# A decoder layer: the key bias as two rows of the scores' stack, a fixed diagonal mask, and the values' products at the end of the head's work

### What is the reference?

```python
qkv = jnp.einsum('bsd,od->bso', x, w_qkv) + b_qkv
scores = jnp.einsum('bqhd,bkhd->bhqk', q, k) * scale
alibi = slopes[:, None] * jnp.arange(1 - S, 1)[None, :]      # per head and key
scores = scores + alibi[None, :, None, :]
scores = jnp.where(causal, scores, -1e9)
out = jnp.einsum('bhqk,bkhd->bqhd', softmax(scores), v)
```

### What was edited?

The bias (slope times position, in two halves) becomes two more rows of the stack, at 96 and 97, against rows of ones in the query's part; both kinds of scores get it from the product. The rows are computed once for all 32 heads, stored to a table in device memory, and SyncE loads the two rows of each unit from it behind the unit's stack transfers of heads 0 to 2. VectorE adds a fixed tile, zero but for the diagonal mask, `exp_bias` and `m_shift` are gone, and two of the exponentials of a head become one. On TensorE the values' products move from behind the next head's scores to the end of the step's work on the head whose halves they use. VectorE does the third part of the scores before the query's low half, and the late splits for the last steps all go to GpSimd. At the start, four input loads and two weight loads are issued ahead of the transfers of the far rows.

```diff
+        sp.wait_ge(rows_done, 7)
+        for unit_par in range(2):
+            for n in range(2):
...
+                sp.dma_start(stack[ROWS:P, unit_par, n, :, :].bitcast(fp32), far_rows).then_inc(stack_ready, 16)
+        sp.wait_ge(bias_rows_done, 2)
+        sp.wait_ge(stack_ready, 64)
+        for half in (HI, LO):
+            row = BIAS_ROW + half
+            sp.dma_start(stack[row:row + 1, 0, 1, :, :].bitcast(fp32), bias_rows[half][0:HG]).then_inc(bias_in, 16)
+        for half in (HI, LO):
+            sp.dma_start(dram["bias_rows"][:, half, :, :], bias_rows[half]).then_inc(bias_rows_stored, 16)
...
             if has(s, 0):
                 wait(sp, qk_done, s * 2 + 2)
-                for j in range(HG - 1):
+                for j in range(HG if isinstance(s, int) and s == 0 else HG - 1):
                     stack_head(s, par, j)
+                if not (isinstance(s, int) and s == 0):
+                    wait(sp, t_scored, (s - 1) * HG * 3)
+                    sp.dma_start(stack[BIAS_ROW:BIAS_ROW + 2, par, 1, :, :].bitcast(fp32),
+                                 dram["bias_rows"][bass.ds(s % NG, 1), :, :, :].rearrange("a n j t -> (a n) j t")
+                                 ).then_inc(bias_in, 16)
@@ gpsimd: make_bias is gone; late splits in every head
-                if j == 2 and isinstance(s, int) and s in LATE_SPLITS:
+                if isinstance(s, int) and s in LATE_SPLITS:
@@ scalar
-            for i in TURNED[k]:
-                lo, width = KEYS_AT[i], T - P * i
-                last = nc.scalar.activation(prob_t[:, slot, lo:lo + width], t_score[k][:, lo - first:lo - first + width],
-                                            ACT.Exp, bias=exp_bias[:, bass.ds(h + i * HEADS, 1)], scale=scale)
-            last.then_inc(exp_done, 1)
+            lo, width = KEYS_AT[TURNED[k][0]], sum(T - P * i for i in TURNED[k])
+            nc.scalar.activation(prob_t[:, slot, lo:lo + width], t_score[k][:, 0:width], ACT.Exp,
+                                 bias=exp_up[:, 0:1], scale=scale).then_inc(exp_done, 1)
@@ vector
-                dve.wait_ge(bias_done, h + 1)
...
-                    in1=bias_tile[:, j % 2, T - width:T], scale=1.0, scalar=MASKED,
+                    in1=diagonal[:, T - width:T], scale=1.0, scalar=MASKED,
...
+                if scores:
+                    bias_scores(h, j, 2, (s - 1) * 2 + j // 2)
                 if j == 1 and has(s, 0):
                     qk_lo(s, par, Q)
-                if scores:
-                    bias_scores(h, j, 2, (s - 1) * 2 + j // 2)
...
-                if isinstance(s, int) and s in LATE_SPLITS and j == 3:
-                    for n in LATE_SPLITS[s][j]:
-                        dve.wait_ge(x_done, n)
-                        split_x(n)
@@ tensor
-                                        stack[0:ROWS, unit_par, 0, j, P * i:P * i + P],
-                                        stack[0:ROWS, unit_par, 1, j, 0:width], start=True, stop=True)
+                                        stack[0:TOP_ROW, unit_par, 0, j, P * i:P * i + P],
+                                        stack[0:TOP_ROW, unit_par, 1, j, 0:width], start=True, stop=True)
...
                     pe.wait_ge(stacked[j], s * 48)
+                    if j == 0:
+                        pe.wait_ge(bias_in, 16 * (s + 1))
+                    if opening and j == 0:
+                        pe.wait_ge(stack_ready, 64)
                     score_piece(h, j, 1 - par, 0)
                     score_piece(h, j, 1 - par, 1)
-                if has(s, -2 if j else -3):
-                    values((s - 2) * HG + j - 1, (j - 1) % HG, par if j else 1 - par, s)
...
                     turned_piece(t, (j - 3) % HG, unit_par, 2)
                 project_next(d)
+                if has(s, -2):
+                    values((s - 2) * HG + j, j, par, s)
```

More of the change, by code:

```diff
@@ L58 @@
 ROWS = 3 * HD
+BIAS_ROW, TOP_ROW, FAR_ROW = ROWS, ROWS + 2, ROWS + 4
 STRETCH, FAR = 20, -1e30
@@ L121, in attention @@
     att = sb("att", [P, TB, HG, HD], fp32)
-    exp_bias = sb("exp_bias", [P, TB * HEADS], fp32)
+    exp_up = sb("exp_up", [P, 1], fp32)
     top = sb("top", [P, 2, 2, TB], fp32)
@@ L134, in attention @@
     zero = sb("zero", [P, 1], fp32)
-    key_pos = sb("key_pos", [P, TB], fp32)
-    place_of = sb("place_of", [P, 5], fp32)
-    m_shift = sb("m_shift", [2 * TB, HEADS // 2], fp32)
+    slope = sb("slope", [H, 1], fp32)
     assert at <= at_raw
     at = at_raw
-    bias_tile = sb("bias_tile", [P, 2, T], fp32)
+    diagonal = sb("diagonal", [P, T], fp32)
     biased_scores = sb("biased_scores", [P, T], fp32)
@@ L164, in attention @@
     v_done = sem("v_done")
-    ramp_done = sem("ramp_done")
-    bias_done = sem("bias_done")
+    diagonal_done = sem("diagonal_done")
     scored = sem("scored")
@@ L170, in attention @@
     stack_ready = sem("stack_ready")
-    tables_flipped = sem("tables_flipped")
-    key_pos_done = sem("key_pos_done")
-    tables_done = sem("tables_done")
+    slopes_flipped = sem("slopes_flipped")
+    slope_done = sem("slope_done")
+    bias_rows_done = sem("bias_rows_done")
+    bias_rows_stored = sem("bias_rows_stored")
+    bias_in = sem("bias_in")
     v_ones = sem("v_ones")
@@ L240, in attention @@
     o_parts = o_ps[:, 0:TB * VP * VW].rearrange("p (b x c) -> p b c x", b=TB, x=VP)
+    bias_rows = [prob_t[0:H, 0, T * n:T * n + T] for n in range(2)]
     misc_v = misc[:, :].rearrange("p (b h c) -> p b h c", b=TB, h=HG)
@@ L262, in place_m @@
             for half in (HI, LO):
-                row = ROWS + half
+                row = TOP_ROW + half
                 target = stack[row:row + 1, unit_par, 0, 2 * pair:2 * pair + 2, :]
@@ L284, in sync @@
         sp.dma_start(consts[:, :], dram["consts"]).then_inc(consts_in, 16)
[L285 to L290, removed]
         load_w(1, Q)
@@ L296, in sync @@
         load_x(C + 3)
+        sp.wait_ge(rows_done, 7)
+        for unit_par in range(2):
+            for n in range(2):
+                far_rows = prob_t[ROWS:P, 0, T * n:T * n + T].unsqueeze(1).broadcast_to([P - ROWS, HG, T])
+                sp.dma_start(stack[ROWS:P, unit_par, n, :, :].bitcast(fp32), far_rows).then_inc(stack_ready, 16)
[6 more added lines that the diff above has]
+            sp.dma_start(dram["bias_rows"][:, half, :, :], bias_rows[half]).then_inc(bias_rows_stored, 16)
         def step(s, par, batch):
+            if has(s, -2):
+                place_m(s - 2, par, 1)
+            if has(s, -1) and not (isinstance(s, int) and s == 1):
+                stack_head(s - 1, 1 - par, 3)
             if isinstance(s, int) and s == 1:
@@ L301, in step @@
                     load_x(n)
[L302 to L306, removed]
+                sp.wait_ge(bias_rows_stored, 32)
             if isinstance(s, int) and s in (UNITS - 2, UNITS - 1):
@@ L343, in split_w @@
                                     w_half[HI][:, kind, :, :].bitcast(fp32), ALU.subtract).then_inc(w_done, 1)
[L345 to L355, removed]
         def mask(h, slot):
@@ L371, in gpsimd @@
         pool.wait_ge(rows_done, 2)
-        nc.gpsimd.affine_select(turned_q, turned_q, [[1, T]], ALU.is_ge, 0.0, base=2 * STRETCH,
+        nc.gpsimd.affine_select(turned_q, turned_q, [[1, T]], ALU.is_ge, 0.0, base=4 * STRETCH,
                                 channel_multiplier=-STRETCH).then_inc(rows_done, 1)
-        nc.gpsimd.affine_select(turned_k, turned_k, [[1, T]], ALU.is_ge, 0.0, base=STRETCH,
+        nc.gpsimd.affine_select(turned_k, turned_k, [[1, T]], ALU.is_ge, 0.0, base=3 * STRETCH,
                                 channel_multiplier=-STRETCH).then_inc(rows_done, 1)
         pool.wait_ge(rows_done, 4)
-        nc.gpsimd.affine_select(turned_q, turned_q, [[-1, T]], ALU.is_ge, 0.0, base=-STRETCH - 1,
+        nc.gpsimd.affine_select(turned_q, turned_q, [[-1, T]], ALU.is_ge, 0.0, base=-3 * STRETCH - 1,
                                 channel_multiplier=STRETCH).then_inc(rows_done, 1)
-        nc.gpsimd.memset(prob_t[ROWS:ROWS + 2, 0, T:2 * T], -1.0).then_inc(rows_done, 1)
+        nc.gpsimd.memset(prob_t[BIAS_ROW:FAR_ROW, 0, T:2 * T], -1.0).then_inc(rows_done, 1)
         pool.wait_ge(rows_done, 6)
+        nc.gpsimd.memset(prob_t[BIAS_ROW:TOP_ROW, 0, 0:T], 1.0).then_inc(rows_done, 1)
+        pool.wait_ge(rows_done, 7)
+        nc.gpsimd.memset(diagonal[:, 0:T - P], 0.0).then_inc(diagonal_done, 1)
+        pool.wait_ge(diagonal_done, 1)
         for n in range(2 * len(FIRST_CHUNKS)):
@@ L387, in gpsimd @@
         split_w(0, V)
+        settled(pool)
+        nc.gpsimd.tensor_copy(diagonal[:, T - P:T], consts[:, TRI:TRI + P]).then_inc(diagonal_done, 1)
         def step(s, par, batch):
@@ L398, in step @@
                     split_w(1, K)
[L399 to L402, removed]
                 if j == 2 and has(s, -1):
@@ L456, in step @@
                 if isinstance(s, int) and s == 1 and j == 2:
-                    act.wait_ge(tables_done, TB + 1)
+                    act.wait_ge(bias_rows_stored, 32)
```

(48 more changed lines are left out.)

### Where does the old version spend its time?

One profiled execution on the slowest core, in us unless ns is written; L12 is line 12 of the kernel. 1 busy time (PEld: TensorE's weight loads), 2 busy tenths in 40 slices (PEclk: granted clock), 3 DMA queues, 4 the chain that ended last, 5 costly groups with the idle time before them and its releaser, 6 DMA issues.

```text
span 1512.3 us, 23777 instructions
## 1 busy us (share of the span) xinstructions
PE 1486.3 (98%) x7994; PEld 1089.9 (72%) x7994; DVE 678.3 (45%) x1294; ACT 634.7 (42%) x1021; POOL 440.4 (29%) x387
## 2 busy tenths in 40 slices
PE   7999999999999999999999999999999999999998
PEld 5788888888777888888888884544478844444786
DVE  4687777877775558612234564322100041222012
ACT  4576777777676333323234432311123322111332
POOL 5687777777772433444000000000000000000000
PEclk9999999999999999999999999999999999999999
DMA  8554554545535422233232321222222214222122
GB/s 244 158 138 130 125 149 116 153 108 148 168 99 182 139 84 84 98 125 111 63 97 85 91 84 56 84 69 83 69 70 70 84 61 148 72 80 83 56 70 98
DMA packets 66902, 160.02 MB, mean 106 GB/s; under 512 B 9616, under 2 KB 10896, under 8 KB 66832
## 3 DMA queue, kind: packets, MB, share of 16 engines
q1 hardware_dynamic: 66256, 158.05, 35.5%
q10 hardware_dynamic: 576, 1.05, 0.2%
HBM read 124.19 MB, written 8.39 MB: 88 GB/s over the span
## 4 chain that ended last, share of the span: by engine, by line
PE 71%; issue 1%; DVE 1%; ACT 0%; POOL 0%; DVEq 0%; POOLq 0%; ACTq 0%
PE bank L1886 26%; PE bank L1297 14%; PE bank L1930 12%; PE bank L1597 12%; PE bank L772 3%; PE bank L1942 1%; PE bank L822 1%; PE bank L794 0%; PE bank L1615 0%; PE bank L1319 0%; PE bank L1311 0%; PE bank L783 0%; PE bank L1895 0%; PE bank L1624 0%; DVE t_lo L586 0%
## 5 line engine op out<-in xcount | busy, mean ns | idle before, releaser
L1886 PE MATMUL bank<-x2t_hi,gu 128*128 128x512 f16 x896 | 339.6, 379 | 0.0
L1886 PE MATMUL bank<-x2t_lo,gu 128*128 128x512 f16 x896 | 339.6, 379 | 0.0
L772 PE MATMUL bank<-t_hi,w_hi 128*128 128x512 f32 x408 | 171.9, 421 | 8.0 <-POOL w_lo L342 5.9
L1886 PEld LDWEIGHTS bank<-x2t_hi,gu 128*128 128x128 f16 x896 | 87.7, 98 | 105.5 <-issue 0.5
L1886 PEld LDWEIGHTS bank<-x2t_lo,gu 128*128 128x128 f16 x896 | 87.7, 98 | 105.1
L772 PE MATMUL bank<-t_lo,w_hi 128*128 128x512 f32 x408 | 162.4, 398 | 0.0
L1930 PE MATMUL bank<-wd,h_hi 128*128 128x512 f32 x416 | 162.2, 390 | 0.0
L1930 PE MATMUL bank<-wd,h_lo 128*128 128x512 f32 x416 | 161.9, 389 | 0.0
L772 PE MATMUL bank<-t_hi,w_lo 128*128 128x512 f32 x408 | 161.6, 396 | 0.0
L614 DVE CUSTOM_DVE_ANT_0 biased_scores<-bank,bias_tile 128x512 f32<-128x512 f32 (+3 forms) x256 | 120.0, 487 | 84.2 <-PE bank L783 71.3
L1796 DVE SCALAR_TENSOR_TENSOR gated<-bank,gated 128x512 f32<-128x512 f32 x56 | 38.7, 691 | 245.4 <-PE bank L1886 245.4
(11 more groups left out here) (181 smaller groups left out, 2580.3 us busy)
## 6 DMA issues: line engine op xcount, KB each, us to landing
gu<-in_gate_up SPq DMA_DIRECT2D x56, 512.0 KB, 3.5
stack<-qk SPq DMA_DIRECT2D x192, 128.0 KB, 2.4
w_raw<-in_wqkv SPq DMA_DIRECT2D x46, 512.0 KB, 3.7
dw_raw<-in_dense SPq DMA_DIRECT2D x42, 512.0 KB, 3.5
ctx_raw<-in_ctx SPq DMA_DIRECT2D x64, 256.0 KB, 2.6
wd_raw<-in_down SPq DMA_DIRECT2D x56, 256.0 KB, 2.7
att_t_scratch<-att_t SPq DMA_DIRECT2D x16, 256.0 KB, 4.2
resid<-in_x SPq DMA_DIRECT2D x2, 2048.0 KB, 10.6
```

Of the source, the lines that this page charges most:

```text
L772: last = nc.tensor.matmul(proj[(par + kind) % 2][:, :], w_half[a][:, kind, c, :], x_half[b][:, batch, c, :], start=(n % (3 * C) == 0), sto ...
L1886: last = nc.tensor.matmul(bank[:, :], gu[:, p, g, c, :], x2t_half[half][:, b, c, :], start=(c == 0 and half == HI), stop=(c == C - 1 and h ...
```

### How long did it take before?

| | before |
|---|---|
| time, median of 3 runs | 1514.41 us |
| profiled execution, time and span | 1514.06 us, 1512.3 us |
| TensorE (PE) busy | 1486.3 us, 98% |
| VectorE (DVE) busy | 678.3 us, 45% |
| ScalarE (ACT) busy | 634.7 us, 42% |
| GpSimd (POOL) busy | 440.4 us, 29% |
| granted TensorE clock, whole span | 0.995 |
| 100 to 140 us, in the middle of attention: PE, DVE, ACT, POOL busy | 40.00, 32.00, 30.79, 30.59 us |

### Did it help?

| | before | after |
|---|---|---|
| time, median of 4 runs each | 1515.23 us | 1566.73 us (1563.98 to 1569.79) |
| profiled execution, time and span | 1514.06 us, 1512.3 us | 1564.11 us, 1562.4 us |
| TensorE busy | 1486.3 us | 1501.3 us |
| VectorE, ScalarE, GpSimd busy | 678.3, 634.7, 440.4 us | 647.7, 628.0, 315.2 us |

A forecast was written before the change was run, and what follows sets the result against it. The prediction took TensorE as the limit inside attention, so its new waits decide: 1514.4 + 22 (row maximum) + 25 (bias rows) - 10 (ends of attention) = 1551 us, range 1518 to 1574.

The forecast's parts named there:

- TensorE is the limit in attention, and the work taken from the other engines brings nothing there: Inside attention, TensorE has no idle time from 60 to 380 us; GpSimd's and ScalarE's lost work is off the path.
- ScalarE lose two exponentials per head: In attention, ScalarE was to lose two exponentials per head, all of it off the path.
- The move of the values' products opens a wait for the split maximum in heads 0 and 2, 30 times 0.75 us, 22 us: Before the turned scores, TensorE waits for m_lo without the values' 0.78 us in the gap: 30 times, 22 us.
- The bias rows come late, 15 times 1.5 to 1.9 us, about 25 us: At each next unit's scores: bias rows, queued behind nine stack transfers, land at 163.3, scores ready at 161.47; about 25 us.
- The two costs were added: In the sum, 22 us for m_lo waits plus 25 us for bias rows, the latter counted from scores with moved values.
- The ends of attention give about 10 us back: At both ends of attention, stalls go or shrink; with the half clock behind them, some 10 us come back.
- The early wait of 2.6 us behind the query's low half: Early in attention, the scores' second part waits 2.6 us; it goes with the new order on VectorE.
- the late 2.8 us behind m_lo: Late in attention, the 2.8 us wait behind m_lo goes with VectorE's late splits.
- the 5.9 us before the second unit's products: Early in attention, the 5.9 us wait for the second unit's weights shrinks by about 3, their loads passing the far rows.

### Why was the prediction right, and which of its terms were off?

Measured was 1566.7 us against 1515.2 before, 51.5 us slower; forecast was 1551 us, with a range from 1518 to 1574.

**The main cause** is that TensorE, which had no idle time in the middle of attention, now waits once per unit (four heads) for the two bias rows. Their load stands last in the SyncE queue, behind the nine transfers that copy the unit's query and key halves into the stack and hold the queue for 6 us. With that load issued ahead of the nine, and nothing else changed, the kernel took 1533.9 us: 32.8 us less. With the values' products also put back behind the next head's scores it took 1509.8 us, so in this order of undoing the move of the values costs another 24.1 us. The kernel before took 1516.8 us beside these two.

**TensorE is the limit in attention, and the work taken from the other engines brings nothing there: right.** With both delays taken out, but GpSimd's bias tiles gone and two exponentials per head merged into one, a unit still takes 25.9 us as before. GpSimd's busy time fell from 440.4 to 315.2 us in the change. The forecast had ScalarE lose two exponentials per head; it lost one (256 before, 192 after, for 64 heads), which off the path makes no difference.

**The move of the values' products opens a wait for the split maximum in heads 0 and 2, 30 times 0.75 us, 22 us: right, mechanism and size.** The turned scores share a bank with the maximum's row, and the chain from the scores to m_lo, the maximum's low half, still takes 2.5 us. The values' products, 0.78 us, had stood in that time. Heads 0 and 2 grew by 0.79 and 0.73 us. Made alone in the kernel before, the move cost 24.2 us; heads 1 and 3 grew as well, by 0.04 to 0.06 us, which I had left out.

**The bias rows come late, 15 times 1.5 to 1.9 us, about 25 us: right in mechanism, too small in size.** In the middle of attention the stretch from head 3's scores to the next unit's grew by 1.90 us, the upper end, though TensorE went on 2.1 us after the load's issue and not 2.4. Fifteen times 1.9 is 28.5 us, and undoing this part alone gave 32.8. The rest goes with longer waits in the first units (3.26 us in the second unit's scores, 2.18 in the third's) and with half a clock behind some of the waits, which the forecast had only at the ends of attention. From 300.0 to 303.4 us, behind a wait of 1.85 us, the granted clock was 0.51, and that head took 8.35 us, not 7.5.

**The two costs were added, and that holds only in this order.** The forecast's term for the bias rows counted from scores already delayed by the moved values, so the two terms could be added. With the values' products put back but the bias rows still late, the kernel took 1564.3 us, only 2.4 us better, which is no more than the scatter of these medians. The moved values had been TensorE work between the unit's last key product and the scores that need the bias rows. Without them the stall grew from about 1.9 to 2.7 us, and seven of ten middle units then ran head 0 partly at 1.2 GHz, at least 1.5 us longer. So the late bias rows alone cost 54.5 us (1564.3 against 1509.8), the moved values alone 24, and both together 57. Behind such a stall the products of 512 columns start 0.43 us apart, and 0.23 us apart before it. That TensorE's clock follows how busy the engine has recently been is what the Trainium skill says in "TensorE: Matmul & The Clock Gate", section "What's actually happening". The traces agree.

**The ends of attention give about 10 us back: right in sign, about 7 us in size.** With both costs undone the kernel took 1509.8 us against 1516.8 before, ratio 0.9954 (0.9939 to 0.9970, so 5 to 9 us). The early wait of 2.6 us behind the query's low half and the late 2.8 us behind m_lo are gone, as forecast. One step of the forecast there failed: the 5.9 us before the second unit's products were to shrink by 3. They vanished (0.2 us is left), but TensorE now arrives early at the first scores and waits 9 to 10 us for the stack transfers. With both costs undone the queue issues these from 31.3 us in place of 28.8, because it first waits for the far rows (the constant rows of the stack) to land and then issues the first bias rows and the table's store. The first scores began at 37.7 us in the changed kernel, in place of 36.4. At the other end the projection waits for late low halves of its input (`t_lo`): 2.1 us before, when VectorE made them, and 3.4 with both costs undone, where GpSimd makes them.

### What carries over to other kernels?

When an engine without idle time runs in a fixed order, work that stands between a producer's start and its consumer is cover for that latency: before moving it, time the chain that it covers (here 2.5 us from scores to m_lo, against 2.0 us of work left). A small load that the next stage waits for goes ahead of the bulk transfers in its queue; here the same 16 KB, issued ahead, were waited for by nobody, and the kernel took 33 us less. A rule near to this stands in the Trainium skill, "DMA: Bandwidth & Descriptors", section "Rules for kernel authors": to overlap a transfer with compute, issue it early, compute, and wait late. The run with the load moved ahead agrees. And undo parts in combination: undoing one part of a change can look nearly worthless (2.4 us here, for the moved values) while a second stall stands behind it.

### What did the runs show of the hardware that I had not expected?

A stall can cost more than its length, and its length alone does not tell which. In the changed kernel nine of the ten middle waits for the bias rows are recorded as 1.33 to 1.85 us, and one as 2.87. Behind those of 1.70 and 1.85 us came half the clock, behind the other eight, that of 2.87 us among them, full speed. With the values' products put back the ten waits are 2.17 to 3.77 us, and behind seven of them came half the clock.

The idle time that the profile records before a product is less than the stall costs: 0.38 us recorded before the turned scores of head 2, and the head is 0.73 us longer.

A split (the subtraction that makes a low half) on VectorE and one on GpSimd that overlap don't both keep their pace. With both costs undone:

```profile
413.62 2.67 POOL L422 TENSOR_TENSOR t_lo<-x_raw,t_hi 128x512 fp32r<-128x512 f32 x2 [0.68 <-ACT t_hi L436]
...
415.18 2.45 DVE L626 TENSOR_TENSOR pt_lo<-prob_t,pt_hi 128x1280 f16<-128x1280 f32 x1 [0.16 <-ACT pt_hi L492]
416.24 3.65 POOL L359 TENSOR_TENSOR w_lo<-w_raw,w_hi 128x1024 fp32r<-128x1024 f32 x1
```

With no split beside it, pt_lo takes 1.48 us. This one starts 1.11 us before t_lo ends and is 0.97 us longer; w_lo, which takes 2.40 us elsewhere, starts 1.39 us before that pt_lo ends and is 1.25 us longer. In the middle of attention a pt_lo that starts in the last 0.6 us of a w_lo takes 1.97 us, and the w_lo keeps its 2.40. So in these rows the one that starts later is the longer one, by nearly the overlap. This may be one reason why the late splits on GpSimd end no sooner; that was not tried by itself.
